# AdaLN block with a gated delta rule: opening in halves, decays stored ahead, gates applied earlier, new orders

## The edit

- x is loaded, counted and normalised in two halves. Two of the four modulation parts (shift and scale of the first norm) come with them; the other two and the gates come after the first round's weights. TensorE computes the columns of the first two ahead of the transposes, those of the others after the gate projection.
- The softplus and gate steps use fused operations; the waits between them go by a semaphore of their own chain. Beta moves behind them in the order.
- The decays are stored in DRAM as soon as they are copied, ahead of the scans for the tables, which read them from PSUM; the store of the last products and its return go behind the return of the first decays.
- 15 pairs of unread 256-column products stand in the first two rounds and before, 12 in the last (`idle_start`, `idle_end`), and single ones of 128 columns between transposes and gate projections.
- In the last round GpSimd multiplies the output weights by the gate, and the residual is added to `acc` before the last pair; the feed-forward's last weights are multiplied by its gate on VectorE, and the last product is added to an already scaled sum. Seven warming products become four.
- All slots of all engines have new positions.

The diff, cut; the slot tables are left out but for one entry, as are the changed waits of single parts:

```diff
+    "idle_start": (-635.5136, -630.6083, -570.0447, -459.3191, -111.4215, -95.7284, -85.4993, 8.6557, 19.2948,
+        52.7057, 56.2215, 78.5623, 108.8375, 112.6759, 222.9427),
...
 FIRST = ("gate_rows", "decays_turned", "products_turned", "exps", "decay", "gates", "residual_gates", "softplus", "beta",
-         "products", "tables")
+         "products", "tables", "idle_start", "last_out", "last_spread", "scans")
+
+LAST = ("idle_end", "residual", "gate_weights")
 
 
 def order(slots):
 
     parts = [(n * SLOTS + at, n, i, name, j) for n in range(NP) for i, (name, ats) in enumerate(slots.items())
-             if "@" not in name and (n == 0 or name not in FIRST)
+             if "@" not in name and (n == 0 or name not in FIRST) and (n == NP - 1 or name not in LAST)
              for j, at in enumerate(slots.get(f"{name}@{n}", ats))]
     return [(n, name, j) for _, n, _, name, j in sorted(parts)]
 
 
 
...
-            sp.dma_start(xs, x_v).then_inc(flag("x_loaded"), 16)
-            sp.dma_start(cT, c_in.rearrange("a (k p) -> p (a k)", p=128), allow_slow_non_contiguous=True).then_inc(
-                flag("c_loaded"), 16)
-            wm_v = wmod.rearrange("(k p) (a m) -> p k a m", p=128, m=D)
-            for i, slot in enumerate((0, 1, 3, 4)):
-                sp.dma_start(wmod_sb[:, :, i * D:(i + 1) * D], wm_v[:, :, slot, :]).then_inc(flag("wmod_loaded"), 16)
-            sp.dma_start(cst[:, :], consts).then_inc(flag("consts_loaded"), 16)
-            sp.dma_start(vld[:, :], valid).then_inc(flag("valid_loaded"), 16)
-            sp.dma_start(wba_sb, w_ba.rearrange("(k p) m -> p k m", p=128)).then_inc(flag("wba_loaded"), 16)
-            sp.dma_start(dtb, bc(dt_bias.unsqueeze(0), [128, NH])).then_inc(flag("gates_loaded"), 16)
-            sp.dma_start(alg, bc(a_log.unsqueeze(0), [128, NH])).then_inc(flag("gates_loaded"), 16)
-            for i, slot in enumerate((2, 5)):
-                sp.dma_start(wgate_sb[:, :, i * D:(i + 1) * D], wm_v[:, :, slot, :]).then_inc(flag("wgate_loaded"), 16)
-            sp.dma_start(nw[:, :], norm_w.unsqueeze(1)).then_inc(flag("nw_loaded"), 16)
-
...
+            sp.dma_start(xs[:, 0:4, :], x_v[:, 0:4, :]).then_inc(flag("x_loaded0"), 16)
+            sp.dma_start(cT, c_in.rearrange("a (k p) -> p (a k)", p=128), allow_slow_non_contiguous=True).then_inc(
+                flag("c_loaded"), 16)
+            wm_v = wmod.rearrange("(k p) (a m) -> p k a m", p=128, m=D)
+            for i, slot in enumerate((0, 1)):
+                sp.dma_start(wmod_sb[:, :, i * D:(i + 1) * D], wm_v[:, :, slot, :]).then_inc(flag("wmod_loaded"), 16)
+            sp.dma_start(xs[:, 4:8, :], x_v[:, 4:8, :]).then_inc(flag("x_loaded1"), 16)
+            sp.dma_start(cst[:, :], consts).then_inc(flag("consts_loaded"), 16)
+            sp.dma_start(vld[:, :], valid).then_inc(flag("valid_loaded"), 16)
+            sp.dma_start(wba_sb, w_ba.rearrange("(k p) m -> p k m", p=128)).then_inc(flag("wba_loaded"), 16)
+            sp.dma_start(dtb, bc(dt_bias.unsqueeze(0), [128, NH])).then_inc(flag("gates_loaded"), 16)
+            sp.dma_start(alg, bc(a_log.unsqueeze(0), [128, NH])).then_inc(flag("gates_loaded"), 16)
...
+            def store_last(n):
+                sp.wait_ge(flag("last_ready"), 1)
+                sp.dma_start(d_last, last32).then_inc(flag("last_in_dram"), 16)
+
+            def spread_last(n):
+                sp.wait_ge(flag("last_in_dram"), 16)
+                sp.dma_start(lastb, bc(d_last.rearrange("h c -> (h c)").unsqueeze(0), [128, NH * NC])).then_inc(
+                    flag("last_spread"), 16)
+
             sp.wait_ge(flag("decays_ready"), 1)
             sp.dma_start(d_alpha.rearrange("h c t -> h (c t)"),
                          alT.rearrange("h c t -> h (c t)")).then_inc(flag("decays_in_dram"), 16)
-            sp.wait_ge(flag("last_in_dram"), 16)
-            sp.dma_start(lastb, bc(d_last.rearrange("h c -> (h c)").unsqueeze(0), [128, NH * NC])).then_inc(
-                flag("last_spread"), 16)
             sp.wait_ge(flag("decays_in_dram"), 16)
 
...
             keep_warm(18, rr[:, 0, :], rr[:, :, :])
-            pe.wait_ge(flag("wmod_loaded"), 64)
+            def mod_columns(j, h):
+                for k in range(KT):
+                    at = j * D + 128 * h
+                    last = PE.matmul(MODB[:, 2 * j + h:2 * j + h + 1], wmod_sb[:, k, at:at + 128],
+                                     scT[:, k:k + 1], start=(k == 0), stop=(k == KT - 1))
+                return last
+
+            pe.wait_ge(flag("wmod_loaded"), 32)
             pe.wait_ge(flag("silu_c"), 1)
-            for j in range(4):
+            for j in range(2):
                 for h in range(2):
-                    for k in range(KT):
-                        at = j * D + 128 * h
-                        last = PE.matmul(MODB[:, 2 * j + h:2 * j + h + 1], wmod_sb[:, k, at:at + 128],
-                                         scT[:, k:k + 1], start=(k == 0), stop=(k == KT - 1))
+                    last = mod_columns(j, h)
             last.then_inc(flag("mod_columns"), 1)
             pe.wait_ge(flag("consts_loaded"), 16)
             for q in range(2):
                     b = bank[2 * k + q]
                     for c in range(4):
                         if k == 0:
+                            if c:
+                                keep_warm(1, ident, ident, C)
                             pe.wait_ge(flag("rows_normed"), 4 * q + c + 1)
                         last = PE.transpose(b[:, 128 * c:128 * (c + 1)], xs[:, 4 * q + c, 128 * k:128 * (k + 1)], ident)
                     last.then_inc(flag("rows_turned"), 1)
             pe.wait_ge(flag("wba_loaded"), 16)
             for c in range(NC):
+                keep_warm(1, ident, ident, C)
                 for k in range(KT):
                     pe.wait_ge(flag(f"hT_ready{k}"), c + 1)
                 for k in range(KT):
                     last = PE.matmul(BAB[:, 64 * c:64 * (c + 1)], hT[:, k, C * c:C * (c + 1)], wba_sb[:, k, :],
                                      start=(k == 0), stop=(k == KT - 1))
             last.then_inc(flag("gates_projected"), 1)
+            pe.wait_ge(flag("late_wmod_loaded"), 64)
+            for j in range(2, 4):
+                for h in range(2):
+                    last = mod_columns(j, h)
+            last.then_inc(flag("mod_columns"), 1)
+
             def fill(n, part, j=0):
 
                 held = before[n, part, j]
-                if held is not None:
+                if held is not None and held[1] not in IDLE_PARTS:
                     read = drained[held[1]]
                     read.need(pe, held[0], (held[2] + 1) * read.per // full[held[1]].per)
                 return bank_of(n, part, j)
...
+                    b = OB if name == "idle_start" else fill(n, name, j)
+                    for _ in range(2):
+                        PE.matmul(b[:, 0:2 * C], ident, cst[:, C_ID:C_ID + 2 * C], start=True, stop=True)
+                elif name == "gate_rows":
 
                     pe.wait_ge(flag("silu_c_spread"), 1)
...
-                        last = PE.transpose(bank[6][:, NH * c:NH * (c + 1)], eT[:, c, :], ident[0:NH, 0:NH])
+                        last = PE.transpose(bank[5][:, NH * c:NH * (c + 1)], eT[:, c, :], ident[0:NH, 0:NH])
                     last.then_inc(flag("products_turned"), 1)
...
+                    if n == 0 and c == 0:
+                        pe.wait_ge(flag("gates_stored"), 1)
+                        pe.wait_ge(flag("tables_ready"), 1)
...
+                    if n == NP - 1:
+                        pe.wait_ge(flag("out_weights_gated"), 1)
...
-            keep_warm(7, ident, cst[:, C_ID:C_ID + 2 * C])
+            keep_warm(4, ident, cst[:, C_ID:C_ID + 2 * C])
...
+            def normalise(q):
+                dve.wait_ge(flag("rstd"), q + 1)
+                dve.wait_ge(flag("variances"), q + 1)
+                for c in range(4 * q, 4 * q + 4):
+                    V.tensor_scalar(xs[:, c, :], xs[:, c, :], mv[:, c, 0:1], rstd[:, c:c + 1], ALU.subtract,
+                                    ALU.mult).then_inc(flag("rows_normed"), 1)
+
+            for q in range(2):
+                dve.wait_ge(flag(f"x_loaded{q}"), 16)
+                for c in range(4 * q, 4 * q + 4):
+                    last = V.bn_stats(stat[:, c, :], xs[:, c, :])
+                then(last)
+                for c in range(4 * q, 4 * q + 4):
+                    last = V.bn_aggr(mv[:, c, :], stat[:, c, :])
+                last.then_inc(flag("variances"), 1)
+            normalise(0)
 
             dve.wait_ge(flag("mod_columns"), 1)
...
+            normalise(1)
 
             dve.wait_ge(flag("mods_stored"), 1)
             for c in range(NC):
             V.tensor_tensor(h_lo[:, 1, :], hT[:, 1, :], h_hi[:, 1, :], ALU.subtract)
             dve.wait_ge(flag("h_rounded"), 1)
             V.tensor_tensor(h_lo[:, 0, :], hT[:, 0, :], h_hi[:, 0, :], ALU.subtract).then_inc(flag("h_split"), 1)
```

(175 more changed lines are left out.)

65 lines of the change are left out of this document (31 added, 34 removed), and 250 rows, old and new, of tables (ACT_SLOTS, DVE_SLOTS, PE_SLOTS, POOL_SLOTS).

## What the kernel has to compute

```python
mod = (_silu(L0_c) @ L0_wmod).reshape(L0_c.shape[0], 6, 1, -1)
sa, ca, ga, sb, cb, gb = (mod[:, 0], mod[:, 1], mod[:, 2], mod[:, 3], mod[:, 4], mod[:, 5])
ga = (2 * (ga >= 0) - 1) * jnp.maximum(jnp.abs(ga), 0.25)
gb = (2 * (gb >= 0) - 1) * jnp.maximum(jnp.abs(gb), 0.25)
h = _layernorm(x, axis=-1) * (1 + ca) + sa        # x: (1, 1024, 256)
x = x + ga * _L0_attn_ref(h, ...)
h = _layernorm(x, axis=-1) * (1 + cb) + sb
x = x + gb * _L0_ffn_ref(h, ...)
```

```python
beta = sigmoid(b);  alpha = exp(-exp(A_log) * softplus(a + dt_bias))
S = S * alpha
v_new = (v - S k) * beta
S = S + k v_new
o = S q          # then o * silu(z), an RMS norm, and a product with W_out (4096 x 256)
```

## Where the time went without the edit

| what | value |
|---|---|
| time, median of 3 runs | 766.97 us (764.47 to 770.66) |
| the profiled execution: its time | 765.99 us |
| its span, slowest core | 764.2 us |
| spans of the 8 cores | 752.7 to 764.2 us |
| PE busy | 686.5 us (90%) |
| DVE busy | 633.8 us (83%) |
| ACT busy | 597.2 us (78%) |
| POOL busy | 193.7 us (25%) |
| chain that ended last | PE 36%, DVE 21%, ACT 20%, DMA 8%, issue 6%, SPq 5% |

### Profiler output for the unedited kernel

The page is one execution under the profiler, slowest core; times in us unless marked ns, Lnnn a source line. Parts: engine busy times, 40 slices in busy tenths (PEclk is TensorE's granted clock), DMA queues, the critical chain, the costliest instruction groups (busy, mean ns, idle before and its releaser), DMA issues.

```text
span 764.2 us, 28907 instructions; the slowest of 8 cores (752.7 to 764.2 us)
## 1 busy us (share of the span) xinstructions
PE 686.5 (90%) x12092; PEld 605.2 (79%) x12092; DVE 633.8 (83%) x1669; ACT 597.2 (78%) x1531; POOL 193.7 (25%) x136
## 2 busy tenths in 40 slices
PE   7864688999999999999999999999999989889797
PEld 6743567878888888888888888888888878788587
DVE  4788767599998989989989999989999888764544
ACT  0363588789899999989999999999999888866131
POOL 1004040414141414242424242424242321210100
PEclk9685799999999999999999999999999999999999
DMA  6121404022222232323222223232323220013920
GB/s 179 62 67 24 117 13 129 10 72 56 86 56 88 54 90 54 90 53 91 53 84 58 85 58 85 58 85 59 86 57 88 54 86 17 17 43 79 255 90 8
DMA packets 112082, 55.34 MB, mean 72 GB/s; under 512 B 81712, under 2 KB 105648, under 8 KB 109904
## 3 DMA queue, kind: packets, MB, share of 16 engines
q1 hardware_dynamic: 111952, 53.50, 27.1%
HBM read 49.01 MB, written 4.46 MB: 70 GB/s over the span
## 4 chain that ended last, share of the span: by engine, by line
PE 36%; DVE 21%; ACT 20%; DMA 8%; issue 6%; SPq 5%; POOL 3%; ACTq 0%; DVEq 0%
PE bank L658 7%; ACT am L1008 5%; SPq L519 4%; DVE cacc L1306 4%; DVE pg L1379 4%; DMA nt<-diagonal_blocks 3%; PE bank L853 3%; DVE xg L1383 3%; DMA diagonal_blocks<-am 3%; PE bank L668 3%; POOL am L1536 3%; PE bank L846 3%; ACT km L1053 3%; DVE cacc L1344 2%; PE bank L913 2%
## 5 line engine op out<-in xcount | busy, mean ns | idle before, releaser
L1344 DVE SCALAR_TENSOR_TENSOR cacc<-xpad,cw,cacc 128x1024 f32<-128x1024 f32 x96 | 133.1, 1387 | 0.5
L1536 POOL TENSOR_TENSOR am<-am,lt 128x1024 f32<-128x1024 f32 x32 | 78.3, 2450 | 146.0 <-ACT am L1008 109.9
L1412 DVE SCALAR_TENSOR_TENSOR rr<-bank,tab,vp 128x128 f32<-128x128 f32 x224 | 67.9, 344 | 23.7 <-PE bank L853 23.0
L658 PE MATMUL bank<-h_hi,w_hi 128*128 128x512 f32 x192 | 70.7, 450 | 11.2 <-ACT cacc L988 4.3
L853 PE MATMUL bank<-st,kT 128*128 128x128 f32 x448 | 76.1, 293 | 4.7 <-DVE st L1426 4.5
L1008 ACT ACTIVATE am<-bank,sj 128x128 f32<-128x128 f32 x256 | 75.6, 450 | 5.4 <-DVE sj L1326 4.3
L987 ACT ACTIVATE xpad<-bank 128x512 f32<-128x512 f32 x96 | 59.1, 616 | 20.7 <-PE bank L658 19.1
L1219 DVE TENSOR_TENSOR_SCAN lt<-lt,cst 128x512 f32<-128x512 f32 x64 | 75.2, 1209 | 0.0
L853 PEld LDWEIGHTS bank<-st,kT 128*128 128x128 f32 x448 | 62.1, 193 | 12.6 <-DVE st L1426 9.2
L1053 ACT ACTIVATE km<-bank,wl 128x128 f32<-128x128 f32 x224 | 66.1, 406 | 4.8 <-PE bank L770 4.7
L988 ACT ACTIVATE cacc<-bank,cw 128x512 f32<-128x512 f32 x96 | 68.0, 708 | 0.2
(11 more groups left out here) (223 smaller groups left out, 1678.2 us busy)
## 6 DMA issues: line engine op xcount, KB each, us to landing
lt<-decays SPq DMA_DIRECT2D x16, 1024.0 KB, 4.8
wq<-in_L_attn_W_qkvz SPq DMA_DIRECT2D x16, 768.0 KB, 4.7
wo<-in_L_attn_W_out SPq DMA_DIRECT2D x16, 256.0 KB, 3.5
diagonal_blocks<-am SPq DMA_DIRECT2D x128, 16.0 KB, 1.7
nt<-diagonal_blocks SPq DMA_DIRECT2D x16, 128.0 KB, 2.1
block_inverses<-xg SPq DMA_DIRECT2D x16, 128.0 KB, 1.7
xd<-block_inverses SPq DMA_DIRECT2D x128, 16.0 KB, 2.2
am<-in_L_ffn_we SPq DMA_DIRECT2D x2, 1024.0 KB, 10.6
```

What stands on the lines that cost most here:

```text
L658: last = PE.matmul(b[:, :], w[:, k, col - KCOL:col - KCOL + 128], h[:, k, 512 * q:512 * (q + 1)], start=(i == 0), stop=(i == len(parts) - 1))
L1344: V.scalar_tensor_tensor(out=cacc[1 + h][:, :], in0=xpad[1 + h][:, j:j + T], scalar=taps[:, 2 + h, j:j + 1], in1=cacc[1 + h][:, :], op0=AL ...
L1412: V.scalar_tensor_tensor(out=rr[:, h, :], in0=STEP[h][:, 0:C], scalar=tab[:, n, 0, h, c:c + 1], in1=vp[n % 2][:, c, h, :], op0=ALU.mult, o ...
L1536: P.tensor_tensor(own, own, decay, ALU.mult).then_inc(am_ready.sem, 1)
```

## On the chip

The kernel now needs 2.9% less time.

The changed kernel took 742.23 us (median of 4 runs, 737.37 to 746.36) beside 765.72 us of the kernel before: a ratio of 0.9712, 95% interval 0.9667 to 0.9757, so 2.9% faster. The profiled execution of the changed kernel was the fastest of its four, 737.37 us; the two profiled executions therefore differ by 28.6 us, not by 23.5. Some executions of every kernel fall into a slower state of the chip; ratios and intervals leave them out and compare with the kernel before as measured beside them, while a median time is over all executions, of which two of four were slow without the first rounds' unread products.

What follows compares the result with a forecast made beforehand. The prediction took VectorE to limit from 34 us and TensorE to be busy 508 of 530 us in the middle. Opening 8 us, middle 1 and end about 3 sum to 12 us of 767: 755 us, range 743 to 766.

Steps and rivals of the forecast that it cites:

- the price of the new orders: Middle, 150 to 680 us: new orders can win little and idle products cost a little; 1 us gained.
- 2 us of idle time filled in the opening: Opening: VectorE fills part of its idle time, also by a higher clock through the idle products; 2 us.
- VectorE as the limit there: From 34 us on VectorE limits: busy 11.35 of 12 and 27.15 of 32 us.
- The opening was to give 8 us in all: Opening: 5 us for the earlier start, 1 for removed work, 2 for filled idle time.
- What the merged softplus and gate steps take out: Opening, VectorE: merged steps remove about 1.2 us of its work, counted as 1 us.
- The middle was taken as bound by TensorE: Middle, 150 to 680 us: TensorE busy 508 of 530 us, so 1 us gained.
- Loading in halves: Opening: two modulation parts and half of x first; transposes about 5 us sooner, 3.2 us products, some 2 us transfer.
- The decay tables were to come back some 10 us earlier: Opening: beta behind the decays, decays stored ahead of 2.62 us of scans; tables some 10 us earlier, filling VectorE's idle time.
- The unread products were to help through a higher clock: Opening: idle products raise the clock, a share of the 2 us of filled idle time; in the middle they cost a little.
- The end was to give 3 us: End: three of seven warming products go, 2.1 us; with the last scaling and its wait, about 3 us.
- The last scaling and most of the wait around it: End: the gate scaling, 0.44 us, and most of the wait around it go ahead of the last product.
- The strongest way to the other side: Middle: new order costs TensorE another 1.5 us in each of 14 rounds, ending at 776 us; slower by over 1%: 0.09.

## Looking back

### Why the prediction was wrong

The forecast was 755 us, 12 us less than before, in a range of 743 to 766; measured were 742.23 us, 23.5 us less than the 765.72 of the kernel before beside it. The direction was right and the gain was twice the forecast. The main cause is the new order of parts on the engines: the same new code, both times without the unread products, took 762.6 us with the old orders (0.998 of before, interval 0.994 to 1.001) and 741.3 us with the new ones (0.970). The new orders under the old code were not tried, so it is open how much of this they need the new code for.

Stretches below are cut at the split of a round: GpSimd's subtraction of the rounded weights, which opens that round's projections. Unless a core is named they are medians over the eight cores. The changed kernel was profiled twice, and two numbers for it are those two executions.

- The step that failed is the price of the new orders. The forecast gave them 1 us in the middle ("can win little there") and counted 2 us of idle time filled in the opening. They are worth 21 us. Between the splits of rounds 0 and 3 they give 11 us: VectorE's work is 90 to 91 us with either order, its idle time 27.1 us with the old and 14.8 us with the new. The forecast had VectorE as the limit there, from 27.15 busy of 32 us. The trace of before did show what it waited for: 8.6 us in three waits for the key norms, of which that in round 1 lasted 2.80 us while scans whose data had landed stood behind it. That row was not read.
- The opening was to give 8 us in all. The split of round 3 came 14.7 and 12.5 us sooner; with the old orders it came 0.7 us sooner. What the merged softplus and gate steps take out (forecast 1 us) was not measured apart.
- The middle was taken as bound by TensorE because it was busy 508 of 530 us. Between the splits of rounds 3 and 15 TensorE still idled 13.2 us, and in the changed kernel 6.8 and 9.4 us; on the slowest core it was 14.2 and 6.2 us. The gain of the middle is the least certain: six profiled executions with the new orders gave 453 to 460 us, the kernel before 462.7, the new code with the old orders 459.9.
- Loading in halves was to start the opening about 5 us sooner, 3.2 for products and 2 for transfers. The row that this was read from names the modulation parts alone, not x. The products ahead of the transposes began 4.2 us sooner on the slowest core and took 1.84 instead of 6.32 us, so they ended 8.7 us sooner; but the first split came only 4.1 and 2.6 us sooner. The difference is in part a wait that the change brought: the small load of the norm weight now stands behind the first round's weights, and VectorE waits for it, 1.8 to 4.8 us on seven of eight cores and 3.1 to 4.9 us on all eight in the second profile. With the loads whole and that load ahead again the first split came at 30.8 us, as before (30.9). So the step held in kind, and the halves as built bring 2.5 to 4 us.
- The decay tables were to come back some 10 us earlier. Their first read was issued at 42.07 instead of 52.93 us, so this held too. But with the old orders the read was also 7.1 us earlier, and round 3 started at 145.4 instead of 146.1 us: under that order the earlier tables bought nothing that can be seen. With beta and the scans put back ahead of the store, in the new order, the first three rounds took 3 to 4 us longer.
- The unread products were to help through a higher clock. The clock rose, from 0.80 to 0.91 of full speed between the splits of rounds 0 and 3 on the slowest cores, and with those of the first rounds left out it was 0.82. The ratio to before was then 0.967, against 0.971 and 0.974 with them, and 0.970 without any: the split of round 3 came 0.8 to 4.5 us later, and no loss is seen in the whole time. A higher clock there was worth nothing that these runs can show.
- The end was to give 3 us, 2.1 of them from three warming products fewer, and gave 5.8 and 6.1 us behind the split of round 15. The warming products went from 4.98 to 1.73 us, 3.2 us less, but not by their number alone. The last round's unread products run directly ahead of them; without these the four took 3.78 us, at a clock of 0.51, and the end was as long (144.6 us, with them 144.7 and 144.4). So whatever they save there is spent elsewhere in that stretch. The last scaling and most of the wait around it were to leave the path, which was counted at 0.9 us. On the slowest core the scaling (0.44 us) and the residual (0.43 us) moved ahead of the last addition but stayed on the chain, and from the start of the last expert's products to the end of VectorE's work it took 1.80 instead of 2.11 us. With the old orders the end gave 2.6 us, so another 3 us behind that split are again the orders'.
- The strongest way to the other side was new orders that cost TensorE another 1.5 us a round. Its busy time between the splits of rounds 3 and 15 was 449.5 us before and 447.5 and 450.1 us after: no such cost is seen.

The four warming products of the kernel without any unread ones ahead of them, in the chain of waits of its slowest core:

```profile
703.62 3.78 PE bank L628 x8
```

How the clock falls is shown by two cores of the kernel before, which ran the same 32 one-column products ahead of the transposes. On core 1 the transfers were there when the first warming products ended, chain of waits:

```profile
1.18 11.03 PE bank L616 x36
12.21 3.46 PE bank L626 x32
```

There the granted clock over the products was 1.00. On the slowest core TensorE idled 3.61 us for the transfer first, and the products took 6.32 us at a clock of 0.56, a mixture of its two levels, 1.2 and 2.4 GHz; over the window from 16 to 34 us it was 0.69 there and 0.83 on core 1. The Trainium skill, "TensorE: Matmul & The Clock Gate", Part 1, says that the slow level is the default and that activity releases the fast one. The fall behind the idle time agrees with it; at the start of the program these traces show 1.00 from 1 us on. By that rule one would expect unread products to raise the clock, and they did; that this saves time is another step, and the runs without them do not show it.

The Trainium skill, "Perfetto Trace Analysis", section "Optimization Strategy", says to look for the gaps on the engine in question and for what each waits for. The 2.80 us ahead of the key norms in round 1 is such a gap, and the new orders filled it; by the busy shares alone, as the forecast went, it could not be priced.

### What to carry to other kernels

Where each engine works off a fixed order, list the engine's gaps with their releasers before pricing a new order, and ask of each whether work that was ready stood behind the wait: 90 us of work with 27 us of idle time is not a bound. Code that made the first decay tables 7 us earlier left the time at 0.998 of before under the old order, so try the new code under the old order and, what was not done here, the reverse. See whether a higher clock moves a mark of the kernel before counting it: 0.82 and 0.91 gave no difference in time. And when loads are moved back in a queue, look for small ones that an engine needs early: one value per partition held VectorE for up to 4.9 us.

### What the runs showed that was not expected

- The same kernel's middle stretch, rounds 3 to 15, took 454.2 us in one execution and 459.8 us in another (medians of eight cores). From 480 to 590 us the cores show a granted clock of 0.97 or 0.98 on seven of eight in the slower one and 1.00 on five of eight in the faster. TensorE was busy 450.1 instead of 447.5 us and idle 9.4 instead of 6.8 us, so the clock can account for about half of the difference; where the other half comes from was not shown.
- In the profile of the kernel before the cores were 752.7 to 764.2 us long with the same work. The first split came at 26.4 to 34.5 us, by whether the first transfers were early enough for TensorE not to idle; in the changed kernel it came at 25.5 to 28.2 us, and at 26.5 to 28.8 us in its second profile.
